# Second attention in pairs: the ninth transpose a step later and on ScalarE, projections and context turns moved

**Trace summary.** How to read it: one execution, slowest core, us unless ns; L and a number is a source line. 1 busy time by engine, 2 the same in 40 slices (tenths; PEclk the granted TensorE clock), 3 DMA queues, 4 the chain that set the end, 5 groups by cost and what they waited for, 6 DMA issues and landing times. The chain is left out here.

```text
span 7217.0 us, 220832 instructions
## 1 busy us (share of the span) xinstructions
PE 6721.5 (93%) x90632; PEld 4662.6 (65%) x90632; DVE 5678.7 (79%) x7593; ACT 5131.6 (71%) x4280; POOL 351.6 (5%) x381
## 2 busy tenths in 40 slices
PE   8786999999999999999999999999999688799978
PEld 7785666666666666666666666666666466455555
DVE  1125999999999999999999999999999444555555
ACT  1114998899899899989989998998999222444431
POOL 0001111100100000000000000000000000000000
PEclk6667999999999999999999999999999555899988
DMA  2101111011011011101101110110111000000000
GB/s 41 28 21 33 37 41 32 29 40 40 26 36 42 27 34 41 39 24 37 42 25 35 42 35 27 38 41 25 37 40 32 4 0 0 16 14 27 27 31 7
DMA packets 113139, 215.30 MB, mean 30 GB/s; under 512 B 20785, under 2 KB 36940, under 8 KB 111887
## 3 DMA queue, kind: packets, MB, share of 16 engines
q1 hardware_dynamic: 111834, 191.62, 8.8%
q0 software_dynamic: 320, 9.44, 0.6%
HBM read 174.94 MB, written 21.36 MB: 27 GB/s over the span
## 5 line engine op out<-in xcount | busy, mean ns | idle before, releaser
L1324 PE MATMUL l_score<-l_unit,l_sel 128*32 128x288 f32 x67584 | 4299.9, 408 | 63.2 <-DVE l_unit L1040 38.6
L1171 ACT ACTIVATE l_unit<-l_q,l_xdup 128x2304 f32<-128x2304 f32 x1920 | 4118.8, 2209 | 114.0 <-PE l_score L1324 77.4
L1324 PEld LDWEIGHTS l_score<-l_unit,l_sel 128*32 128x32 f32 x67584 | 2803.6, 109 | 1411.2 <-issue 338.5
L1040 DVE TENSOR_SCALAR l_unit<-l_q,l_xdup 128x2304 f32<-128x2304 f32 x2304 | 3232.5, 1411 | 63.0 <-PE l_score L1324 60.5
L1082 DVE SCALAR_TENSOR_TENSOR l_wide_acc<-l_row,l_minus_k,l_wide_acc 128x576 f32<-128x576 f32 x1512 | 1219.3, 809 | 0.0
L1961 DVE TENSOR_REDUCE mq_mx<-mq_wide 128x1 f32<-128x576 f32 (+1 forms) x320 | 240.4, 751 | 251.3 <-PE mq_wide L2130 251.1
L904 POOL TENSOR_TENSOR l_vbs<-l_vb,l_bvb 128x64 f32<-128x64 f32 x288 | 214.7, 746 | 3652.0 <-PE l_score L1348 3514.3
L1195 ACT ACTIVATE l_e<-l_e,l_vb 128x576 f32<-128x576 f32 x288 | 223.0, 774 | 180.9 <-DVE l_e L1093 164.5
L2053 ACT ACTIVATE mq_p<-mq_wide,mq_nmx 128x576 f32<-128x576 f32 (+1 forms) x320 | 233.7, 735 | 143.2 <-DVE mq_nmx L1963 141.1
L1203 ACT COPY l_at<-l_turn 128x512 f32<-128x512 f32 x288 | 166.5, 578 | 159.4 <-PE l_score L1348 138.4
L2043 ACT COPY mq_pt<-mq_turned 128x512 f32<-128x512 f32 (+1 forms) x160 | 86.8, 542 | 234.2 <-PE mq_turned L2144 234.2
(11 more groups left out here) (339 smaller groups left out, 4955.1 us busy)
## 6 DMA issues: line engine op xcount, KB each, us to landing
l_row<-q_scratch SPq DMA_DIRECT2D x512, 288.0 KB
q_scratch<-l_signed_q SPq DMA_DIRECT2D x72, 144.0 KB, 4.1
fno_w_modes<-in_f_modes POOLq DMA_DIRECT2D x4, 2304.0 KB, 15.3
mq_cr<-ctx_scratch SPq DMA_DIRECT2D x8, 1152.0 KB, 5.3
ctx_scratch<-mq_c_out SPq DMA_DIRECT2D x8, 1024.0 KB, 4.3
fno_lhs<-fno_spec SPq DMA_DIRECT2D x64, 72.0 KB, 2.0
ctx_scratch<-mq_c_out SPq DMA_DIRECT2D x8, 128.0 KB, 4.2
out_dram<-res SPq DMA_DIRECT2D x4, 256.0 KB, 3.7
```

Of the source, the lines that this page charges most:

```text
L1040: nc.vector.tensor_scalar(unit[:, (KEYS * p + g) % RING, :, :].rearrange("p a t -> p (a t)"), q[:].rearrange("p a t -> p (a t)"), xdup[:, ...
L1171: nc.scalar.activation(unit[:, (KEYS * p + g) % RING, :, :].rearrange("p a t -> p (a t)"), q[:].rearrange("p a t -> p (a t)"), ACT.Relu, b ...
L1324: last = mm(score[32 * j:32 * j + 32, 2 * (p % 3) + half, 0:288], sel[:, j, 15 - g:47 - g], unit[:, (KEYS * p + g) % RING, j, 288 * half:2 ...
```

**Old kernel.**

- median of 3 runs: 7201.31 us (7198.47 to 7211.75)
- profiled execution: 7218.7 us, span 7217.0 us
- TensorE busy over the span: 6721.5 us (93%)
- VectorE, ScalarE busy: 5678.7 us (79%), 5131.6 us (71%)
- from 6195 to 6930 us: TensorE, VectorE, ScalarE busy: 682.59, 432.04, 348.29 us of 735
- granted TensorE clock from 6195 to 6930 us: 0.98

**Computes.**

```python
q = jnp.einsum('bsc,oc->bso', x, Wq).reshape(b, s, H, KD).transpose(0, 2, 1, 3)
k = jnp.einsum('bsc,oc->bos', x, Wk)
v = jnp.einsum('bsc,oc->bos', x, Wv).reshape(b, s, KD)
attn = jax.nn.softmax(jnp.einsum('bhsd,bdt->bhst', q, k) * scale, axis=-1)
ctx = jnp.einsum('bhst,btd->bhsd', attn, v)
ctx = ctx.transpose(0, 2, 1, 3).reshape(b, H * KD, s)
out = jnp.einsum('bcp,oc->bop', ctx, Wo)
```

**Modification.** The "last" transpose of a chunk moves from the end of its step to the next step, right behind the scores and ahead of "a" and "b", and its copy moves from VectorE to ScalarE. The turning back of the context moves behind the context products of the same step. The projections for the next batch move from steps 1, 6 and 16 to 3, 8 and 18 of a batch, and the second part of the output product from step 14 to 16. The context products wait for the copy of "b" at their start and for that of "last" ahead of the ninth block.

```diff
-    OUTS = {11: (0, (0, 1, 2)), 14: (1, (3, 4))}
-    PROJECT = {1: "q01", 6: "kv", 16: "q23"}
+    OUTS = {11: (0, (0, 1, 2)), 16: (1, (3, 4))}
+    PROJECT = {3: "q01", 8: "kv", 18: "q23"}
...
         m = n - LAG
+        if 0 <= m - 1 < STEPS:
+            t_order.append(("last", m - 1))
         if 0 <= m < STEPS:
             t_order += [("a", m), ("b", m)]
...
-        if 0 <= m < STEPS:
-            t_order.append(("last", m))
...
-        t_copied[fill] = fill[1] + 1 if fill[0] == "a" else 1 + sum(f[0] != "a" for f in t_copied)
+        by_scalar = fill[0] in ("a", "last")
+        t_copied[fill] = 1 + sum((f[0] in ("a", "last")) == by_scalar for f in t_copied)
...
-                v.wait_ge(s_turn, t_at["last", m] + 1)
-                nc.vector.tensor_copy(pt[:, m // 5 % 2, 8, t0:t1], bank_of(("last", m))[:, 0:r]).then_inc(s_tv, 1)
...
+            def copy_last(m):
+                t0, t1, r = chunk(m)
+                act.wait_ge(s_turn, t_at["last", m] + 1)
+                nc.scalar.copy(pt[:, m // 5 % 2, 8, t0:t1], bank_of(("last", m))[:, 0:r]).then_inc(s_ta, 1)
...
             for n in range(END):
                 m = n - LAG
+                if 0 <= m - 1 < STEPS:
+                    copy_last(m - 1)
                 if 0 <= m < STEPS:
                     copy_a(m)
...
-                    pe.wait_ge(*t_emptied(("last", m)))
+                    pe.wait_ge(*t_emptied(("b", m)))
...
                     else:
+                        pe.wait_ge(*t_emptied(("last", 5 * P + chunks[-1])))
                         mm(cx[:, 0:t1 - t0], last_vals[:, k, :], pt[:, at, 8, t0:t1], start=False, stop=True, skip_group_check=True).then_inc(s_cx, 1)
...
                 m = n - LAG
+                if 0 <= m - 1 < STEPS:
+                    turn_last(m - 1)
                 if 0 <= m < STEPS:
                     turn_main(0, m)
                     turn_main(1, m)
-                if back_of(n):
-                    turn_back(*back_of(n))
                 work = group_of(n)
                 if work:
                     context(*work)
+                if back_of(n):
+                    turn_back(*back_of(n))
                 if out_of(n):
                     project_out(*out_of(n))
-                if 0 <= m < STEPS:
-                    turn_last(m)
```

More of the change, by code:

```diff
@@ L1900, in t_emptied @@
         def t_emptied(fill):
-            return (s_ta if fill[0] == "a" else s_tv), t_copied[fill]
+            return (s_ta if fill[0] in ("a", "last") else s_tv), t_copied[fill]
         def chunk(n):
@@ L1971, in copy_b @@
                 nc.vector.tensor_copy(pt[:, P % 2, 4:8, t0:t1], bank_of(("b", m)).rearrange("p (j s) -> p j s", j=4)[:, :, 0:r]).then_inc(s_tv, 1)
-            def copy_last(m):
-                t0, t1, r = chunk(m)
-                v.wait_ge(s_turn, t_at["last", m] + 1)
-                nc.vector.tensor_copy(pt[:, m // 5 % 2, 8, t0:t1], bank_of(("last", m))[:, 0:r]).then_inc(s_tv, 1)
             def normalise(P, g):
@@ L2018, in _ @@
                     add_out(*out_of(n))
-                if 0 <= m < STEPS:
-                    copy_last(m)
                 if n < STEPS and PROJECT.get(n % STEP) == "kv" and n // STEP + 1 < B:
```

**After the run.** The kernel now needs 0.55% less time.

Measured side by side, the changed kernel took 7181.55 us and the kernel before 7221.11 us (medians of 16 runs each); the ratio is 0.9945, 95% interval 0.9931 to 0.9959, so about 40 us less.

A forecast was written before the change was run, and what follows sets the result against it. TensorE was taken to set the pace, busy 682.6 of 735 us, leaving 52 us idle to save from. Terms -15.7 - 19.5 + 6 gave -29 us, 27 counted: 7174 us, range 7158 to 7196 us.

The forecast's parts named there:

- projections and output moved: Projections' waits for ScalarE's exp: 28.8 us idle, less 3 us left and 6.3 us in unfilled light steps, 19.5 us saved.
- turning back moved, on top of that: Turning back of the context: its whole wait for ScalarE's copy of the first four transposes goes, 15.7 us saved.
- ninth transpose a step later, by ScalarE: Second four transposes: they need the bank ScalarE empties of the ninth; nearly hidden, costing 3 to 8 us.
- The rival forecast: Ninth's copy taken up behind an exp: 160 steps lose 0.3 us, 48 against 35 us saved, about 7214 us; no separate chance.
- the forecast's own reason: Second four transposes: first four cover about 0.52 us, ScalarE's copy takes under 0.3 us; half-width chunk shows some 0.1 us.
- Its premise: Changed stretch, 6195 to 6930 us: TensorE sets the pace, so savings come from its idle 52 us or from nothing.

**Why the prediction was right.**

**The main cause.** The gain comes from where TensorE's work stands relative to the exp. The stage, timed from the ninth score product of its first step to that of its last, took 772.2 us before and 39.4 us less after. With the projections and the second output part moved alone it lost 32.6 us, with the turning back moved alone 20.5 us, and with both moved and the ninth transpose left as it was 46.4 us. The two overlap almost only in the steps lengthened by a lower TensorE clock (11.6 us before, 3.1 us in the change). Without those the parts add up:

| part | forecast | measured, lengthened steps taken out |
|---|---|---|
| projections and output moved | -19.5 us | 760.6 to 739.6: -21.0 us |
| turning back moved, on top of that | -15.7 us | 739.6 to 724.3: -15.3 us |
| ninth transpose a step later, by ScalarE | +6 us (3 to 8) | 724.3 to 729.7: +5.4 us |
| steps lengthened by the clock | none | 11.6 to 3.1: -8.5 us |
| sum | -29 us (27 counted) | -39.4 us |

That the time lies so near the forecast, 7181.55 us against 7174, is in part luck. The forecast took 27 us off a kernel before of 7201.31 us; measured side by side this kernel took 7221.11 us, 19.8 us more, and the change took off 39.6 us, 12.6 more than counted. The two errors largely offset each other.

**The projections.** The forecast held that a projection behind a light step (one that transposes the chunk of 64 tokens) idles about 1.44 us for the exp, nearly nothing behind the new step, and that an unfilled light step then idles 0.45 us. In the steps that is what happened: steps 1 and 3 together took 11.20 us before and 10.50 after, steps 6 and 8 11.63 and 10.92 (even batches), 0.7 us less, where 1.44 - 0.15 - 0.45 = 0.84 was reckoned; what took the other 0.14 us was not separated. The reason is a loop: a score product needs the place that the exp of the step before frees, and that exp waits for both maxima. The loop takes 3.72 us, and once the pipeline had filled no step of the two kernels was shorter. When VectorE's second maximum was cut to 64 columns, light steps without a projection fell from 3.72 to 3.19 us, and a projection's wait from 1.44 to 0.91, with TensorE's work unchanged, which rules out that TensorE's own amount of work set them.

**The output product.** The forecast gave its move no price of its own. A turn step gave up 1.64 us for it (6.15 to 4.51 us), and a light step took it in for 0.53 us over its 3.72, because the loop would have held TensorE idle there anyway. With projections and output moved alone, steps 14, 16 and 18 together went from 17.90 to 16.08 us in even batches, 1.8 us less where about 1.3 for the projection had been counted. This more than makes up what the projections' pairs fell short of, and covers the small excess of the term (21.0 against 19.5 us).

**The turning back.** All of its wait was to go, 15.7 us; its idle time in the trace fell from 17.4 to 0.6 us, and each step with a turn lost about 0.27 us. It now follows the context products, over 1 us, which cover ScalarE's copy of 0.58 us. The wait in the kernel before, timeline:

```profile
6502.85 1.09 PE L2144 MATMUL mq_turned<-ident,mq_p 128*128 128x128 f32 x8
...
6503.54 0.58 ACT L2043 COPY mq_pt<-mq_turned 128x512 f32<-128x512 f32 x1 [1.14 <-PE mq_turned L2144]
...
6504.18 0.55 PE L2173 MATMUL mq_turned<-ident,mq_ct 128*128 128x128 f32 x3 [0.24 <-ACT mq_pt L2043]
```

**The ninth transpose.** The rival forecast, that ScalarE takes its copy up late and costs 0.3 us in each of 160 steps, fell in its cause: the copy starts 0.04 us after the transpose's end in all steps of the running pipeline. But the forecast's own reason fell as well. It held that the first four transposes nearly hide the copy, but for some 0.1 us with the half-width chunk. In fact the copy still ends after them, and the eight transposes took 1.24 us instead of 1.04 in most steps, 0.95 instead of 0.71 in light steps; over the stage their time rose by 25.3 us. That only 5.4 us of it lengthened the stage, close to the 6 forecast, was luck: the loop hides the wait in the steps of 3.72 us, the steps with a projection took as long with it as without, and in turn steps the wait is shorter (1.09 us) or stands in place of another. It costs 0.2 us in step 13 and 0.3 us in the two light steps with an output. With the ninth left as it was and the rest moved, the stage took 725.8 us instead of 732.8: this part of the change is a loss, net of lengthened steps 5.4 us. Its two halves, the later place and the copy by ScalarE, were not run apart.

**The term that was missing.** The sum came out 10 us too small, 8.5 of them because it held no term for TensorE's clock. Its premise was that a saving comes out of TensorE's idle time or not at all. With projections, output and turning back moved, TensorE's idle time in the stage fell from 58.0 to 20.9 us, but its busy time fell too, from 714.2 to 704.8 us. In the kernel before, seven steps were 1.5 to 2.0 us longer than the same step of other batches, all with a projection behind a light step. Their granted clock, from 0.62 to 0.83 by step, is lower than the 1.00 of the undisturbed ones. Two windows of the kernel before, one over a projection's matmuls after such a wait and one over an undisturbed step (PEclk is the third field from the end):

```profile
6563.90:6567.70 3.80, 3.77 (x10) 2.05 (x10) 0.00 (x0) 0.87 (x3) 0.00 (x0) 0.59 0.00 0
6586.10:6593.00 6.90, 5.46 (x29) 3.09 (x29) 2.19 (x6) 3.58 (x10) 0.00 (x0) 1.00 0.00 0
```

and the projections of both in the timeline, the first at the lower of the clock's two levels (1.2 against 2.4 GHz) right behind its wait, the second at full clock behind a wait as long:

```profile
6562.22 0.27 PE L2149 MATMUL mq_turned<-ident,mq_p 64*128 64x64 f32 x1
6563.93 3.81 PE L2099 MATMUL mq_wide<-xt,mq_wq 128*128 128x128 f32 x8 [1.44 <-ACT mq_p L2053]
6567.68 1.28 PE L2116 MATMUL mq_wide<-mq_keys,mq_q 64*128 64x512 f32 x6
...
6589.45 2.29 PE L2099 MATMUL mq_wide<-xt,mq_wq 128*128 128x128 f32 x8 [1.44 <-ACT mq_p L2053]
```

Eight matmuls took 3.81 us there and 2.29 us at full clock. The Trainium skill ("TensorE: Matmul & The Clock Gate", Part 1) says that a hardware block sets this clock by how busy TensorE has been recently; the rows agree in that the drops stand behind idle time. What stays open is how many drops a run has: the profiled runs with projections behind light steps lost 11.6, 6.7 and 6.0 us to them, those with the projections moved 3.1, 0, 1.5 and 1.5 us, one trace each. So the 8.5 us of this pair of traces may be more than the typical difference. About 1.8 us of them repeat: the clock is at the lower level in the stage's second step in all seven traces, and the step took 8.87 us where a projection stands in it and 3.97 where none does, 2.0 and 0.25 us over the same step of other batches.

**What to carry to other kernels.**

Measure a pipelined kernel by its step: the time between the same instruction of two steps shows which steps are held by a loop through other engines (here 3.72 us whatever TensorE did) and which by the engine itself. Work that doesn't itself wait for the loop is cheap in a step of the first kind: the second output part cost 0.53 us there and 1.64 us in a step of the second kind. Work that does wait for the loop is not: a projection, which needs the exp to free its place, added 3.12 us to a light step (6.84 over 3.72) and 2.41 to the step that holds it now (6.78 over 4.37). And a wait between two blocks of work could be covered here by putting a third block between them, as the context products between the transposes and the turning back. A change of several parts can hold one that loses; only running the parts apart showed that here.

**What was not expected of the hardware.**

An idle wait of 1.44 us, in a stretch where TensorE was otherwise over 90% busy, was followed in 6 of 20 projections inside the stage of the kernel before by matmuls at the lower clock, at 1.5 to 1.7 us each time; a seventh, of 2.0 us, stands at the stage's start. The other 14 waits, as long, were followed by none. In the changed kernel two lengthened steps remain, each behind TensorE's wait for VectorE to copy the new keys and values (the third such wait was followed by none). The wait is 1.30 us in the timeline of one of them, and the granted clock fell from 1.00 to 0.50 at 6306.2 us, 1.8 us after its end:

```profile
6304.39 0.43 PE L2117 MATMUL mq_wide<-mq_keys,mq_q 64*64 64x128 f32 x2 [1.30 <-DVE mq_last_vals L1954]
...
6306.65 1.98 PE L2164 MATMUL mq_cx<-mq_pt,mq_vals 128*64 128x256 f32 x8
```

The eight context products after it take 1.98 us instead of 1.08.
